# Five buffers in place of four for the residual sums of a graph layer with LayerNorm

**Trace summary.** How to read it: one execution, slowest core, us unless ns; L and a number is a source line. 1 busy time by engine, 2 the same in 40 slices (tenths; PEclk the granted TensorE clock), 3 DMA queues, 4 the chain that set the end, 5 groups by cost and what they waited for, 6 DMA issues and landing times.

```text
span 682.1 us, 18375 instructions
## 1 busy us (share of the span) xinstructions
PE 601.6 (88%) x5196; PEld 542.4 (80%) x5196; DVE 600.5 (88%) x3045; ACT 440.0 (65%) x1267; POOL 469.7 (69%) x481
## 2 busy tenths in 40 slices
PE   5167699999999999999999999999999999998850
PEld 2056688898888899899988898988999899997640
DVE  4456488999999999999999999999999999999982
ACT  0012115787777777777777777777778778777671
POOL 0677777777777777777777777777777777776001
PEclk9559899999999999999999999999999999998885
DMA  3264334666666666666666666665666666663121
GB/s 97 48 147 80 75 75 95 151 158 142 157 137 159 143 148 163 143 147 161 147 143 155 147 145 151 158 150 138 149 162 151 142 155 158 145 151 77 40 56 51
DMA packets 200062, 88.66 MB, mean 130 GB/s; under 512 B 79843, under 2 KB 192567, under 8 KB 199960
## 3 DMA queue, kind: packets, MB, share of 16 engines
q1 hardware_dynamic: 184920, 72.07, 42.5%
q0 software_dynamic: 15040, 15.40, 12.1%
HBM read 61.51 MB, written 25.91 MB: 128 GB/s over the span
## 4 chain that ended last, share of the span: by engine, by line
POOL 47%; DVE 19%; issue 17%; PE 9%; ACT 3%; DMA 2%; POOLq 1%; SPq 0%; DVEq 0%
POOL v_sb L586 46%; DVE hot L1227 4%; DVE stats L1260 4%; DVE r_sb L1243 2%; ACT out_sb L686 2%; DVE y L1270 2%; PE bank L825 2%; PE bank L771 2%; PE bank L829 1%; PE bank L776 1%; PE bank L810 1%; DMA v_sb<-in_x,src_now 1%; PE bank L745 1%; PE bank L814 1%; POOL win_src_i L569 1%
## 5 line engine op out<-in xcount | busy, mean ns | idle before, releaser
L586 POOL DMA_INDIRECT v_sb<-in_x,src_now x448 | 447.2, 998 | 136.7 <-issue 136.3
L686 ACT ACTIVATE out_sb<-r_sb,shift,rstd 112x64 f32<-112x64 f32 x880 | 302.4, 429 | 1.8 <-DVE shift L1219 1.8
L663 ACT COPY vt_sb<-bank 96x512 f32<-96x512 f32 x112 | 65.2, 582 | 209.7 <-PE bank L814 206.7
L825 PE MATMUL bank<-node_w,xt_sb 128*112 128x128 f32 x896 | 183.3, 287 | 0.0
L829 PE MATMUL bank<-y,hot 128*112 128x128 f32 x896 | 173.9, 276 | 7.1 <-DVE hot L1227 6.9
L825 PEld LDWEIGHTS bank<-node_w,xt_sb 128*112 128x112 f32 x896 | 128.2, 179 | 25.7 <-issue 25.7
L1260 DVE BATCH_NORM_STATS2 stats<-r_sb 112x6 f32<-112x64 f32 x896 | 145.6, 205 | 1.0
L829 PEld LDWEIGHTS bank<-y,hot 128*112 128x112 f32 x896 | 130.0, 179 | 8.5 <-DVE hot L1227 8.5
L771 PE MATMUL bank<-edge_w,vt_sb 96*128 96x128 f32 x896 | 121.7, 279 | 11.0 <-ACT xt_sb L665 9.1
L1227 DVE TENSOR_SCALAR hot<-order,pair_col,alpha 128x112 f32<-128x112 f32 x448 | 123.9, 346 | 0.3
L771 PEld LDWEIGHTS bank<-edge_w,vt_sb 96*128 96x128 f32 x896 | 110.5, 194 | 14.7 <-ACT xt_sb L665 11.9
(11 more groups left out here) (246 smaller groups left out, 504.4 us busy)
## 6 DMA issues: line engine op xcount, KB each, us to landing
x_sb<-in_x SPq DMA_DIRECT2D x111, 224.0 KB
out<-out_sb SPq DMA_DIRECT2D x111, 224.0 KB
pair_b<-pair_scratch SPq DMA_DIRECT2D x112, 112.0 KB
v_sb<-in_edge_attr SPq DMA_DIRECT2D x448, 16.0 KB
v_sb<-in_x,src_now POOLq DMA_INDIRECT x448
dst_rows_i<-in_dst SPq DMA_DIRECT2D x1, 195.3 KB
local_scratch<-local SPq DMA_DIRECT2D x1, 120.0 KB, 2.1
pair_scratch<-pair SPq DMA_DIRECT2D x1, 120.0 KB, 2.2
```

What stands on the lines that cost most here:

```text
L586: pool.indirect_dma_start(out=v_sb[:, j % VRING, w, 0:F], out_offset=None, in_=x, in_offset=bass.IndirectOffsetOnAxis(ap=src_now[:, j // 6 ...
L686: last = nc.scalar.activation(out_sb[:, slot, b, :], r_sb[:, (j - 13) % 4, b, :], ACT.Identity, bias=shift[:, (j - 13) % 4, b:b + 1], scal ...
L825: nc.tensor.matmul(h[0:PW, at:at + 2 * F], xt_sb[:, (j - 9) % RING, w, :], node_w[:], start=False, stop=False)
```

**Timings so far.**

| | before |
|---|---|
| median of 3 runs | 684.39 us (679.68 to 687.17) |
| profiled execution: its own time / its span | 683.68 us / 682.1 us |
| granted TensorE clock, mean | 0.952 of full speed |
| TensorE busy (matmul) | 601.6 us (88%) |
| VectorE busy | 600.5 us (88%) |
| GpSimd busy | 469.7 us (69%) |
| ScalarE busy | 440.0 us (65%) |
| chain that ended last | POOL 47%, DVE 19%, issue 17%, PE 9%, ACT 3% |

**Task.**

```python
h_src, h_dst = nfeats[src], nfeats[dst]
e = h_src @ attn_w[0, :64] + h_dst @ attn_w[0, 64:] + attn_b[0]
e = where(e >= 0, e, 0.2 * e)
m = h_src @ proj_w[:, :64].T + efeats @ proj_w[:, 64:].T
alpha = segment_softmax(e, dst)
z = segment_sum(alpha[:, None] * m, dst)
h = relu(concatenate([nfeats, z], axis=1) @ apply_w.T + apply_b)
out = layernorm(x + h)
```

**Change tried.**

`r_sb` gets five buffers, indexed by the quad's number modulo five; everything else of the LayerNorm stays at four. The write of `r_sb` for quad e waits for the normalisation of quad e-5. The instruction that computes `shift` waits on `s_norm` too.

```diff
+RRING = 5
-        r_sb = sb("r_sb", [PW, 4, 8, F])
+        r_sb = sb("r_sb", [PW, RRING, 8, F])
...
-                        last = nc.scalar.activation(out_sb[:, slot, b, :], r_sb[:, (j - 13) % 4, b, :], ACT.Identity,
+                        last = nc.scalar.activation(out_sb[:, slot, b, :], r_sb[:, m % RRING, b, :], ACT.Identity,
...
                     dve.wait_ge(s_ln, k * 2 + 2)
+                    ge(dve, s_norm, q - 13 + 2)
                     nc.vector.scalar_tensor_tensor(shift[:, at:at + 2, :], mean2[:, at:at + 2, :], -0.5,
...
                     dve.wait_ge(s_h, e + 1)
-                    dve.wait_ge(s_norm, e + 1)
-                    nc.vector.scalar_tensor_tensor(r_sb[:, (j - 10) % 4, :, :].rearrange("p c f -> p (c f)"),
+                    ge(dve, s_norm, e + 5 - RRING)
+                    nc.vector.scalar_tensor_tensor(r_sb[:, (q - 10) % RRING, :, :].rearrange("p c f -> p (c f)"),
...
-                        last = nc.vector.bn_stats(stats[:, (j - 10) % 4, b, :], r_sb[:, (j - 10) % 4, b, :])
+                        last = nc.vector.bn_stats(stats[:, (j - 10) % 4, b, :], r_sb[:, (q - 10) % RRING, b, :])
...
-                            last = nc.vector.tensor_scalar(out_sb[:, m % 3, b, :], r_sb[:, m % 4, b, :],
+                            last = nc.vector.tensor_scalar(out_sb[:, m % 3, b, :], r_sb[:, m % RRING, b, :],
```

**Outcome.** The edit saved 1.3% of the run time.

The changed kernel takes 674.49 us (median of 4 runs, 672.57 to 676.57), the kernel before 683.53 us beside it (4 runs). The ratio is 0.9871, with a 95% interval of 0.9828 to 0.9914: faster by 1.3%, or 9.0 us, where 683.0 us was forecast.

A forecast was written before the change was run, and what follows sets the result against it. The prediction took GpSimd's gathers to bound most of the span, and VectorE and ScalarE the tail. From 684.4 us it took 2.5 us of tail waits and added 1.1 us of issue gaps: about 683.0 us, range 678.5 to 687.0.

The forecast's parts named there:

- The gathers set the pace: Up to the last gather's data: GpSimd, waiting for nobody, sets the pace with 448 gathers, 5.21 us for a quad.
- The old wait of VectorE for ScalarE, 17.4 us in sum: Ahead of `r_sb`, 26 places: idle time behind GpSimd's pace, so removing it only makes VectorE wait elsewhere.
- The tail gives 1 to 2.5 us: After the gathers, some 66 us: VectorE's waits for ScalarE, 2.6 us in four places, give back 1 to 2.5 us.
- The gathers' stretch of 583.9 us stays: Up to the last gather's data: 447.2 us of gathers at 998 ns each plus 136.7 us of idle time, unchanged.
- The further wait never blocks and costs only its issue: On VectorE: its count was already waited for one step earlier; some 56 issue gaps, 9 us, hidden while GpSimd paces.
- the 0.16 us that I took from a gap on the chain: On VectorE: the issue cost claimed for each further wait, 0.16 us.
- the 1.1 us that I put down for it: In the tail: seven issue gaps of the further wait cost at most 1.1 us.

**Why the prediction was wrong.**

The forecast was 683.0 us (678.5 to 687.0) with the change worth 1 to 2.5 us in the tail and nothing before it; 674.5 us were measured. The main cause of the gain, as the runs show it: the further wait, a semaphore wait that the change puts ahead of VectorE's `shift` instruction and that never blocks, shortens the gathers that set the pace by some 5 us, and the loosened wait of `r_sb` takes 2.3 us out of the tail, the stretch from TensorE's last transposes to the end. Each part alone brought some 2 to 4 us: 680.9 us with the further wait in the kernel before, 680.3 us with it and five buffers but the old wait of `r_sb`, 680.5 us with the loosened wait and no further one. With both it was 674.5 us (again 675.9 us), and the kernel before took 683.2 to 683.6 us beside them.

**The gathers set the pace: right.** With a fourth of them left out the kernel before fell to 660.2 us. The old wait of VectorE for ScalarE, 17.4 us in sum, was indeed hidden: with the gathers at their old length, loosening it brought 3 us, most of it in the tail.

**The tail gives 1 to 2.5 us: right.** From the last transposes to the end it took 64.5 us before and 62.3 us after; it was 65.1 us in both kernels that had the further wait and the old wait of `r_sb`, and 62.2 to 62.6 us in the five traces with the loosened wait and all gathers.

**The gathers' stretch of 583.9 us stays: wrong, and this is the step that failed.** I took 998 ns for a gather as given, because GpSimd waits for nobody. The mean hid that the median was 947 ns and that longer gathers, 89 of them over 1 us, made up the difference, 22.9 us in all; GpSimd's lost time stood in its busy time and not in its idle time. It depends on VectorE's instructions: in the steps that compute `shift` the gathers' time over 0.95 us was 10.9 and 9.3 us in the two kernels without the further wait, and 2.9 to 5.6 us in the six with it; in the other steps it was 8.4 to 10.4 us in all eight (kernels with all gathers and `hot`, VectorE's four instructions for the matrix of edges, in its first form). The whole stretch of the gathers, first start to last, was 582.6 us before and 577.1 after.

**The further wait never blocks and costs only its issue: half right.** It never blocks; a wait for a count that holds from the start measured 674.9 us. But it didn't cost the 0.16 us that I took from a gap on the chain: from the start of the instruction ahead of `shift` to that of `shift` the median is 72 ns before and 68 ns in the changed kernel, and from there to the first `hot` 86 and 90 ns. Nor does the tail hold the 1.1 us that I put down for it: with the loosened wait it took 62.3 us with the further wait and without it. Its effect was not a cost but the shorter gathers.

What can happen between the two engines is seen in single pairs of steps. First the kernel before, GpSimd and then VectorE (start, length), then the changed kernel; in both, `hot` starts 0.53 us after a gather:

```profile
375.96 1.28 POOL L586 DMA_INDIRECT v_sb<-in_x,src_now  x1 [0.30 <-issue]
```

```profile
376.40 0.16 DVE L1219 SCALAR_TENSOR_TENSOR shift<-mean,rstd 112x16 f32<-112x16 f32 x1
376.49 0.32 DVE L1227 TENSOR_SCALAR hot<-order,pair_col,alpha 128x112 f32<-128x112 f32 x1
```

```profile
364.30 0.94 POOL L587 DMA_INDIRECT v_sb<-in_x,src_now  x1 [0.30 <-issue]
```

```profile
364.75 0.16 DVE L1221 SCALAR_TENSOR_TENSOR shift<-mean,rstd 112x16 f32<-112x16 f32 x1
364.83 0.45 DVE L1229 TENSOR_SCALAR hot<-order,pair_col,alpha 128x112 f32<-128x112 f32 x1
```

Before, `hot` takes its 0.32 us and the gather is 0.33 us longer; after, the gather takes its 0.94 us and the first `hot` is 0.13 us longer. In these pairs one gives way to the other, and either outcome is found in either kernel. The Trainium skill, SBUF — State Buffer, section "SBUF: two separate sides", states that VectorE's operations in a two-port mode and GpSimd's share one port pair, that whichever starts first holds it for the whole instruction, and that the other blocks. The second pair agrees with it: the gather began first and `hot` took longer, 0.45 us in place of 0.32. The first pair doesn't: there too the gather began 0.53 us ahead, and yet it was the gather that took longer, 1.28 us. Where `hot` began 0.5 to 0.6 us after a gather in a shift step, the gather was over 0.1 us too long in 38% of 21 cases in the two kernels without the further wait, and in 8% of 79 in the six with it.

Such pairs are the smaller part of the difference. A larger part lies in the gathers that start up to 1 us after the first `hot` of a shift step: their time over 0.95 us was 3.4 and 5.1 us without the further wait and 0.4 to 1.1 us with it, and 2.2 to 4.1 us in the other steps of all eight. VectorE took no longer for it: the four `hot` of a shift step lasted 1.12 and 1.11 us without the wait and 1.09 to 1.11 us with it. So that the gathers gain what `hot` gives up isn't shown.

That VectorE's instructions bear on the gathers' length fits one more run: with `hot` alone in another form the gathers took 464.7 us in place of 447.2, and the span grew by as much, 17.3 us. This is weaker evidence, since the trace is of one of the two longest executions (701.0 us), while the 1.3% by which the kernel was slower is that of the two shortest. The expectation that `hot` was the one culprit fell with it, since other instructions then met the gathers.

**Whether the two parts help each other isn't shown.** By the ratios the loosened wait alone gave 0.5%, the further wait alone 0.4% with four buffers and 0.6% with five, and both together 1.2 to 1.3%. The sum, 0.9 to 1.0%, lies at the lower end of the interval of both together, 0.9 to 1.7%, and each part has an interval of its own of 0.2% or more either way. The traces don't settle it. With the further wait alone in the kernel before, TensorE's last transposes began 6.2 us behind the last gather in place of 1.9 us, as if VectorE's wait for ScalarE ahead of `r_sb`, 13.4 us in sum, held the quads back. But with five buffers and the same two waits that wait was 15.7 us, and the transposes began 3.2 us behind, as in the changed kernel (3.1 us).

**What stays open.** The further wait alone shortened the gathers by 5.2 and 7.0 us in its two traces, but brought only 2.2 and 3.3 us of time; where the rest goes isn't shown. Why a wait that holds already, standing ahead of `shift`, leaves fewer gathers lengthened isn't shown; the traces give the starts and lengths on the two engines, not what decides between them. The same wait ahead of `hot` in the other steps left their 9.2 us as they were and the kernel at 675.3 us. So the 5 us belong to this sequence of instructions, and another edit to VectorE's stream may take them away again. No run here isolated a shared port as the mechanism, or showed in what mode `hot` runs.

**What to carry to other kernels.**

An engine that waits for nobody may still lose time to another one inside its busy time: compare the mean with the median of its instructions before taking their length as fixed. A change of two parts can take time off two stretches by two causes, here the tail and the gathers' stretch; run the parts apart and together, and compare the sum with its noise before you say that they help each other. And an edit that shouldn't matter, like a wait that always holds, has to be run alone before the gain is given to the other one.

**What the runs showed of the hardware.**

A semaphore wait that already holds cost VectorE nothing that can be measured: from the start of the instruction ahead of `shift` to that of `shift` the median was 67 to 77 ns in the four traces without it and 67 to 70 ns in the seven with it, and the tail took 62.3 us either way. Yet one such wait, for a count of 1, ahead of `shift` went with gathers some 4 us shorter (440.9 us with it, 445.1 us without). The length of one and the same gather instruction ranged from 940 ns to over 3,100 ns, and its mean over a run, between 981 and 1,037 ns in the kernels with all gathers, differed from kernel to kernel, while its median stayed at 944 to 947 ns.
